# The scatters of the second and third stream each wait for those of the stream before

### What does this kernel compute?

```python
x = _L0_xattn_ref(x, ctx, ...)      # self attention, cross attention, MLP
x = _L1_xattn_ref(x, ctx, ...)
x = _L2_xattn_ref(x, ctx, ...)
x = _L3_xattn_ref(x, ctx, ...)      # self attention, cross attention, then:

def _fuse_moe(x, ln_g, ln_b, rw, rb, fc1_w, fc1_b, fc2_w, fc2_b):
    h = _ln(x, ln_g, ln_b)
    logits = h @ rw.T + rb
    vals, idx = jax.lax.top_k(logits, 2)
    gates = jax.nn.softmax(vals, axis=-1)
    hf = h.reshape(N, D)
    h1 = jax.nn.gelu(jnp.einsum('nd,efd->enf', hf, fc1_w) + fc1_b[:, None, :], approximate=False)
    eo = jnp.einsum('enf,edf->end', h1, fc2_w) + fc2_b[:, None, :]
    gathered = eo[idx.reshape(N, 2), jnp.arange(N)[:, None], :]
    return x + (gathered * gates.reshape(N, 2)[..., None]).sum(axis=1).reshape(x.shape)
```

### What does the change do?

In the steps `spread:1` and `spread:2` POOL first waits until the four scatters of the preceding stream have landed (each adds 16 to the semaphore when it has). All else stays.

```diff
                         pool.wait_ge(normed_done, NORM_N[(11, s)])
+                        if s > 0:
+
+                            pool.wait_ge(spread_in[s - 1], 4 * 16)
                         for u in (2 * s, 2 * s + 1):
                             for k in range(2):
                                 j = 2 * u + k
                                 nc.gpsimd.indirect_dma_start(
                                     xs[:, :], IndirectOffsetOnAxis(ap=slot_i[:, j:j + 1], axis=0),
                                     rows_out[:, u, :], None).then_inc(spread_in[s], 16)
```

### What does the profiler show before the change?

How to read it: one execution, slowest core, us unless ns; L and a number is a source line. 1 busy time by engine, 2 the same in 40 slices (tenths; PEclk the granted TensorE clock), 3 DMA queues, 4 the chain that set the end, 5 groups by cost and what they waited for, 6 DMA issues and landing times. The chain is left out here.

```text
span 590.4 us, 18832 instructions; the slowest of 8 cores (575.6 to 590.4 us)
## 1 busy us (share of the span) xinstructions
PE 537.8 (91%) x7456; PEld 413.6 (70%) x7456; DVE 435.5 (74%) x1081; ACT 336.4 (57%) x703; POOL 245.9 (42%) x354
## 2 busy tenths in 40 slices
PE   4889779999999999999999998999889987599987
PEld 3456557676788779778786766788667765467666
DVE  2998988887877876868738898966888996045553
ACT  2477686544344426444344566778888845246543
POOL 0145655540110220231779875657454446203330
PEclk9999999999999999999999999999999999699999
DMA  7444103000010000000003314000000001201103
GB/s 167 134 118 145 38 2 91 3 3 1 3 37 28 2 2 3 3 2 2 1 2 79 91 50 117 24 25 2 3 3 3 2 3 37 52 1 55 52 27 100
DMA packets 12230, 22.33 MB, mean 38 GB/s; under 512 B 2616, under 2 KB 9152, under 8 KB 11440
## 3 DMA queue, kind: packets, MB, share of 16 engines
q1 hardware_dynamic: 11152, 19.05, 12.4%
q0 software_dynamic: 992, 2.06, 1.0%
HBM read 18.52 MB, written 3.88 MB: 38 GB/s over the span
## 5 line engine op out<-in xcount | busy, mean ns | idle before, releaser
L1697 POOL TENSOR_SCALAR rstd<-stat 128x2 f32<-128x2 f32 x52 | 11.8, 227 | 217.2 <-DVE stat L1274 216.5
L1144 ACT ACTIVATE pT<-work 128x512 f32<-128x512 f32 x128 | 68.9, 596 | 53.5 <-PE work L864 52.7
L1409 DVE TENSOR_REDUCE top<-sc 128x16 f32<-128x1024 f32 x64 | 76.4, 1217 | 8.8 <-PE sc L842 5.7
L1422 DVE TENSOR_TENSOR probs<-sc,top 128x1024 f32<-128x1024 f32 x64 | 77.4, 1215 | 2.0 <-PE work L864 1.5
L1135 ACT ACTIVATE probs<-probs 128x1024 f32<-128x1024 f32 x64 | 66.9, 1055 | 13.0 <-DVE probs L1422 12.6
L864 PE MATMUL work<-const,probs 128*128 128x128 f32 x512 | 67.9, 276 | 4.6 <-ACT probs L1135 4.2
L1721 POOL TENSOR_SCALAR rows_out<-raw,stat,rstd 128x128 f32<-128x128 f32 x88 | 70.2, 806 | 2.4
L864 PEld LDWEIGHTS work<-const,probs 128*128 128x128 f32 x512 | 56.2, 141 | 11.9 <-ACT probs L1135 6.4
L757 PE MATMUL work<-hT,w_sb 128*128 128x256 f32 x192 | 48.2, 383 | 0.0
L1325 DVE TENSOR_SCALAR keys<-work,col 128x256 f32<-128x256 f32 x64 | 30.7, 483 | 22.9 <-PE work L757 22.8
L931 PE MATMUL work<-w_sb,attT 128*128 128x128 f32 x320 | 46.0, 283 | 0.8 <-DVE att L1455 0.4
(11 more groups left out here) (192 smaller groups left out, 1157.7 us busy)
## 6 DMA issues: line engine op xcount, KB each, us to landing
w_sb<-weights SPq DMA_DIRECT2D x9, 512.0 KB, 4.3
w_sb<-weights SPq DMA_DIRECT2D x2, 1024.0 KB, 8.5
w_sb<-weights SPq DMA_DIRECT2D x1, 2048.0 KB, 9.7
row<-rows SPq DMA_DIRECT2D x1, 1344.0 KB, 11.5
w_sb<-weights SPq DMA_DIRECT2D x1, 1280.0 KB, 6.6
xs<-no_rows SPq DMA_DIRECT2D x4, 315.9 KB, 4.3
c_tok<-xs SPq DMA_DIRECT2D x19, 66.5 KB
probs<-ys SPq DMA_DIRECT2D x3, 256.0 KB, 3.5
```

Source lines behind the costliest of these rows:

```text
L1144: nc.scalar.activation(pT[:, u % 2, 4 * half:4 * half + 4, :], bank, ACT.Copy)\
L1409: nc.vector.tensor_reduce(top[:, u % 2, :].rearrange("p (g j) -> p g j", g=RG), shift_operands(u)[0], X_AXIS, ALU.max).then_inc(max_done, 1)
L1422: nc.vector.tensor_tensor(probs4, S4, top4, ALU.subtract).then_inc(scores_read, 1)
```

### How fast was the old version?

| | before |
|---|---|
| median of 3 runs | 590.98 us (590.77 to 591.1) |
| the profiled execution's own time | 592.2 us |
| its span, the slowest core (core 5) | 590.4 us |
| PE busy | 537.8 us (91%) |
| DVE busy | 435.5 us (74%) |
| ACT busy | 336.4 us (57%) |
| POOL busy | 245.9 us (42%) |
| DMA queue of POOL (q0), share of 16 engines | 1.0% |

### What was predicted before the run?

Die 1 was taken to bound the kernel through a stall lasting while POOL scatters; two waits of 1.17 us add 2.3 us to 590.98, giving 593.3 us, put at 592.8 since some cores may lose only a part; range 583 to 595.5.

### Did it help?

New time over old: 0.994, so faster.

| | before | after |
|---|---|---|
| median | 591.04 us (590.77 to 592.22, 4 runs) | 587.38 us (586.91 to 589.14, 4 runs) |
| ratio of the runs | | 0.994, 95% interval 0.9914 to 0.9965 |
| the profiled execution's own time | 592.2 us | 589.14 us |
| its span, the slowest core | 590.4 us (core 5, die 1) | 587.3 us (core 0, die 0) |
| PE busy, slowest core | 537.8 us | 536.1 us |

The account below looks back on a forecast made before the run.

Parts of the forecast that it names:

- That die 1 sets the time, and that the stall comes with the scatters: Die 1 ends 12.3 us after die 0; while POOL scatters, core 5's VectorE and TensorE idle over 8 us.
- The stall does not: I expect it to last while scatters are under way: Die 1's stall isn't swallowed by the rows' slack; it ends 2.3 us later, so the kernel takes 593.3 us.
- That each wait costs 1.17 us: Each added drain: 1.44 us from last issue's end to SyncE's go, less 0.27 between scatters; both 2.34 us.
- That the rows have a slack of over 10 us, which swallows the waits: SyncE asks for sorted rows at 507.30, TensorE turns one at 523.12; this swallows the last landing's move to 509.6.
- The rival of the forecast: Unbroken scatters hold back VectorE's work; drains let it through, die 1 wins up to 8 us: near 583; faster 0.37.

### Why the time fell where a rise was forecast

**The main cause, shown.** On one die of the chip a train of 12 scatters (indirect DMAs by which POOL writes the tokens' rows), one about every 1.23 us, held back TensorE's semaphore increments, its notices that a bank is filled, by up to 10 us. On the slowest core before, four finished banks were announced 9.2 to 10.4 us late, VectorE and TensorE both idled, TensorE for 8.0 us, and this die ended 12.3 us after the other. The two waits cut the train into three trains of four, the pieces of idle time that late increments cost TensorE on the disturbed die (the one whose increments come late) shrank to 1.0 us at most, and 591.04 us became 587.38 us. A pause of 2.3 us in POOL in place of each wait did the same (587.77 us); a delay of 4.9 us put ahead of an unbroken train did nothing (593.63 us, ratio 0.9994); without eight of the scatters the dies ended alike (583.05 us).

**That die 1 sets the time, and that the stall comes with the scatters: right for the profile it was read from.** From the moment when the slots are known to the first sorted tile it was 22.6 us on core 0 and 33.3 us on core 5 before, 10.7 of the 12 us between them; leaving out eight scatters brought the dies to within 1.5 us of each other. The forecast counted only the idle time. TensorE stood idle from 499.65, its granted clock fell to the lower level at 504.2, and it rose again at 514.4, after TensorE had worked from 507.69 on. An estimate from these times: 8.0 us idle, and half of the 6.7 us worked at half speed, make 11.4 us, about the 10.7 us measured.

**"The stall does not: I expect it to last while scatters are under way": this step failed.** The forecast took the stall as something that goes on as long as scatters do, so two added gaps could only lengthen it, by 2.3 us to 592.8 us. The runs showed that it builds up in a long train sent without slack and that a gap ends it or keeps it from forming. With the one wait ahead of the third stream, VectorE and TensorE went on while POOL was still waiting, at 501.11 and 501.52, before the next scatter at 502.21. The end of the stall at the last landing, which the forecast read as "lasts as long as scatters do", was the first gap that the kernel before offered. Nor was the hold complete without one: on core 6 before, TensorE went on at 502.8 and 506.3 after idle pieces of 1.4 and 2.9 us, while the last scatter was sent at 506.53.

**That each wait costs 1.17 us: too small.** It was taken from the gap to SyncE's go, not to POOL's next scatter. With both waits in, POOL on core 5 idled 2.34 and 2.47 us where it idles 0.27 us otherwise, so 2.07 and 2.20 us each; on core 0, the slowest, the second wait took 4.33 us, 4.03 us above its usual 0.30. In that wait lay a fetch of 16 KB of instructions (506.42 to 507.52), and the last packet of the scatter follows it. Cores 4 and 7, with 4.25 and 4.16 us, have such a fetch ahead of the last landing too; the five cores with 2.11 to 2.47 us have none there. That the fetch caused the long wait was not tried.

**That the rows have a slack of over 10 us, which swallows the waits: true only with the stall in place.** It was read on a core that stood idle for 8 us. On core 0 before, where nothing stalled, the first tile landed at 509.90 and TensorE turned it at 512.21, a slack of 2.3 us. The two waits cost 5.9 us on core 0 after (1.85 and 4.03), so the sorted rows bound TensorE: it waited 4.39 us for the first tile, and its granted clock then was 0.82 of full speed from 510 to 520 us and 0.84 from 520 to 530. From the moment when the slots are known to the end, the cores of the quick die (the other one) took 87.3 to 88.9 us before, those of the slow die 98.0 to 100.7 us, and those of both dies 92.6 to 95.5 us after. So of the some 11 us that the stall had cost the slow die about half was given back, and this stretch is 5.2 us shorter on the slowest core. The spans of the slowest cores differ by only 3.1 us (590.4 and 587.3), as core 0 after knew its slots 2.0 us later than core 5 before, at a point that the change doesn't touch; the medians differ by 3.7 us.

**The rival of the forecast**, with 583 us, was that an unbroken train of scatters holds something back and that the two waits let it through. That much held, though what was held back was TensorE's increments and not VectorE's work. Its time was too low by the price of the later rows: the forecast put both waits at 2.34 us and the quick die lost about 5. That shorter gaps are enough is shown by five pauses of about 0.8 us in POOL, one ahead of every second scatter, with no wait for landings: 585.53 us.

**Not settled:** what on the chip delays the increments, and why on one die. It was die 1 in the profile before and die 0 in the profile after and in the six experiments. The program doesn't decide it, for in all 32 later runs of the kernel before the slow die was die 0. The record does not name the chip of the first runs, so another chip isn't excluded. The Trainium skill, "DMA: Bandwidth & Descriptors", section "Why a DMA increments its semaphore by 16 and not by 1", says that each engine's last descriptor is a write to the semaphore. The trace agrees on the quick die of the kernel before, with 64 landings recorded for a stream's four scatters; on the other die only 11 to 31 are. Both would fit a shortage in the handling of semaphore writes, but the increments of VectorE and ScalarE, which came at once, speak against a general one. Which part of the chip is short was not tried, nor whether the recording of the trace has a part in it. Records are missing on that die also where the stall was gone (1,138 to 1,169 landings against 1,461 to 1,465 with the five short pauses), so missing records alone don't make the stall. Nor was it tried to tell a late increment from a late result of the matmul, whose end the profile only models.

### What carries over to other kernels?

Where two dies run the same program and end 12 us apart, look at the first stretch in which their timelines differ, and compare when a finished instruction's increment is recorded with when it ended. A train of indirect DMAs from POOL, sent as fast as it can, may cost the other engines more than its own time. A short piece of POOL work between pairs of them removed the stall as well as waits for landings did and gave the lowest time with all the work done (585.53 us), though the two kernels were not timed side by side. And a slack read on a stalled core is no slack once the stall is gone: take it from a core that doesn't stall, and from the landing on. On core 0 before SyncE asked at 507.88, the first tile landed at 509.90, and TensorE turned it at 512.21: 2.3 us, and not over 10.

### What did the runs show of the hardware?

- TensorE's increment of a semaphore, normally recorded 0.01 to 0.02 us after the matmul, came up to 10.4 us late on one die while POOL's scatters ran. VectorE's and ScalarE's own increments in the same stretch came at once. While POOL returned results, TensorE's came up to 2.3 us late, on the same die alone.
- POOL's next scatter starts 0.7 us after the landing that releases it (chain of waits of core 0 after, start and length in us):

```profile
497.17 2.36 DMA xs<-rows_out,slot_i
...
499.57 0.71 issue
500.28 0.96 POOL xs L1759
```

- The stall costs more than its length: the granted clock of TensorE fell during it, at 504.2 on core 5, after TensorE had stood idle from 499.65, and rose at 514.4. Each row gives a stretch, its length, the busy time of PE, PEld, DVE, ACT and POOL, the clock as a share of full speed, the DMA share and GB/s. Core 5 before, in the second row at the lower of the two levels (1.2 GHz), and then core 0 before, at the upper one (2.4 GHz):

```profile
498.00:507.00 9.00, 1.65 (x13) 1.25 (x12) 0.67 (x3) 0.00 (x0) 6.24 (x7) 0.84 0.17 54
507.00:512.00 5.00, 4.00 (x9) 2.74 (x10) 1.05 (x3) 1.78 (x4) 0.00 (x0) 0.50 0.56 94
```

```profile
507.00:512.00 5.00, 5.00 (x34) 4.31 (x33) 1.11 (x5) 1.96 (x5) 0.00 (x0) 1.00 0.43 89
```

In these 5 us TensorE did 9 matmuls of 256 columns on core 5, and 34 on core 0, of which 8 had 256 columns and most others 128. For the same shape, seven matmuls of 256 columns took 3.35 us on core 5 (from 509.23) and eight took 1.99 us on core 0 (from 507.87).
